# Two layers on eight cores: final rows without SyncE's pacing, mask pieces and squares earlier, outputs ahead of stalled loads

## What was changed

The pacing table is emptied. The load of a tile's second-product rows (`load_z`) is split from that of its x1 rows; for tiles 8 to 10 it comes behind tile 7's outputs. Mask pieces 10 and 11 get buffers of their own in the third ring slot and are issued ahead of the third narrow columns; ScalarE's sums over them come one or two tiles earlier, and the last narrow columns wait for the sum over piece 11. Pieces 40 to 63 are issued and summed earlier among the wide jobs (16 pieces with the job of index 6, the last 8 with that of index 7). The 64 squares begin at output 42 instead of 58 and end at output 116 instead of 121; the means that they need are written ahead of the mask of the third columns.

```diff
--- before.py
+++ after.py
@@ -103,7 +103,7 @@
 
 
 
-PACE = {2: (7, 11), 3: (7, 15), 4: (6, 11), 5: (6, 15), 6: (5, 11), 7: (5, 15)}
+PACE = {}
 NCA = 10
 NCB = 8
 
@@ -253,7 +253,10 @@
 FIRST_UNIT = units_of("a", JA[0])
 
 
-SQUARES = {58 + n: n for n in range(4 * NT)}
+AHEAD = {5: (32, 8), 6: (40, 16), 7: (56, 8)}
+
+
+SQUARES = {42 + 2 * n if n < 12 else 53 + n: n for n in range(4 * NT)}
 
 
 def host_layouts(W, mask, baseW, gateW, loraA, loraB):
@@ -382,8 +385,9 @@
     def mpiece(q):
         if q < 8:
             return xT[:, 8 * D + q * 2048:8 * D + (q + 1) * 2048]
-        if q == 10:
-            return misc[:, 8320:10368]
+        if q in (10, 11):
+            z = 2 * SLOT + (q - 10) * 2048
+            return ring[:, z:z + 2048]
         return reg[:, (q % 2) * 2048:(q % 2 + 1) * 2048]
 
     wsum = reg[:, 0:1024].bitcast(F32)
@@ -425,7 +429,7 @@
 
     s_w = [sem(f"s_w{i}") for i in range(5)]; s_wa = sem("s_wa")
     s_n = [sem(f"s_n{i}") for i in range(NARROW)]
-    s_m = pair("s_m"); s_m10 = sem("s_m10"); s_lb = pair("s_lb")
+    s_m = pair("s_m"); s_mw = pair("s_mw"); s_lb = pair("s_lb")
     s_x = [sem(f"s_x{i}") for i in range(NT)]
     s_me = [sem(f"s_me{i}") for i in range(8)]
     s_st = [sem(f"s_st{i}") for i in range(4)]; s_id = sem("s_id")
@@ -465,12 +469,12 @@
     NPIECE = 64
 
     def piece_sem(q):
-        return s_me[q] if q < 8 else s_m10 if q == 10 else s_m[q % 2]
+        return s_me[q] if q < 8 else s_mw[q - 10] if q in (10, 11) else s_m[q % 2]
 
     def piece_count(q):
-        if q == 10:
+        if q in (10, 11):
             return 16
-        return 16 * (q // 2 - (4 if q % 2 == 0 and q > 10 else 3))
+        return 16 * (q // 2 - (4 if q > 11 else 3))
 
     def wait_mask(eng, q):
 
@@ -487,7 +491,7 @@
                 for q in range(q0, q0 + n):
                     if q in (8, 9):
                         g.wait_ge(c_wm, 1)
-                    if q >= 11:
+                    if q >= 12:
                         wait_mask(g, q - 2)
                     g.dma_start(mpiece(q), mk[q // 8][:, (q % 8) * 2048:
                                                       (q % 8 + 1) * 2048]
@@ -503,6 +507,8 @@
 
             def columns(c):
 
+                if c == 3:
+                    wait_mask(g, 11)
                 g.dma_start(wslot(c), wtn[c - 1]).then_inc(s_n[c], 16)
 
             def weights(item, dst, src):
@@ -551,9 +557,8 @@
                 token_rows(t)
             mask_of(8, 1)
             token_rows(NT - 1)
-            mask_of(9, 1)
+            mask_of(9, 3)
             columns(2)
-            mask_of(10, 2)
             mask_of(12, 4)
             columns(3)
             mask_of(16, 8)
@@ -561,12 +566,9 @@
             a_piece(JA[4], 1)
             mask_of(24, 8)
             a_piece(JA[5], 0)
-            made = 32
             for j in range(5, len(JA)):
                 a_piece(JA[j], 1)
-                if made < NPIECE:
-                    mask_of(made, 8)
-                    made += 8
+                mask_of(*AHEAD.get(j, (0, 0)))
                 if j + 1 < len(JA):
                     a_piece(JA[j + 1], 0)
             weights(AG_ITEM[0], wslot(AG_ITEM[0], KC * AGW), ag)
@@ -642,8 +644,12 @@
                     sy.wait_ge(c_mm, CNT.mm_of["b", PACE[t][0] * SW, PACE[t][1]])
                 if t == 0:
                     wait_store(sy, CNT.store_of["b", G0[-1]])
+                sy.dma_start(fx(t), x1s[t]).then_inc(s_fx[t % 3], 16)
+                if t < 8:
+                    load_z(t)
+
+            def load_z(t):
                 c = 0 if t < 8 else 2 * SW
-                sy.dma_start(fx(t), x1s[t]).then_inc(s_fx[t % 3], 16)
                 wait_store(sy, CNT.store_of["b", t])
                 sy.dma_start(fz(t)[:, c:], stg["b"][t][:, c:]
                              ).then_inc(s_z[t % 3], 16)
@@ -659,6 +665,8 @@
                                  fo(n)).then_inc(s_out[OUT[n][0]], 16)
                 if t + 3 < NT:
                     load_final(t + 3)
+                for r in ((8, 9, 10) if t == 7 else (t + 3,) if 7 < t < NT - 3 else ()):
+                    load_z(r)
             for n in range(2 * NT - 4, 2 * NT):
                 b, uses = OUT[n]
                 sy.wait_ge(s_out[b], 16 * (uses + 1))
@@ -846,7 +854,7 @@
             mask_sums(4)
             mask_sums(5)
             after = {1: [6, 7], CNT.mm_of["a", 0, 15]: [8], CNT.mm_of["a", NW, 12]: [9],
-                     CNT.mm_of["a", NW, 15]: [10, 11]}
+                     CNT.mm_of["a", NW, 13]: [10], CNT.mm_of["a", NW, 14]: [11]}
             for kind, job, tiles in steps():
                 if kind == "tg":
                     tg += 1
@@ -1251,24 +1259,22 @@
             masked(JA[1], 0)
             for t in range(2, NT):
                 centred(t)
+            v.wait_ge(c_xs, NT)
+            v.tensor_scalar(S("nm0", 0, NT), S("xs", 0, NT), -1.0 / D, None,
+                            ALU.mult).then_inc(c_nm, 1)
             mask_set(8, 4)
             masked(JA[2], 0)
             mask_of(12, 4)
             masked(JA[3], 0)
-            v.wait_ge(c_xs, NT)
-            v.tensor_scalar(S("nm0", 0, NT), S("xs", 0, NT), -1.0 / D, None,
-                            ALU.mult).then_inc(c_nm, 1)
             mask_of(16, 8)
             masked(JA[4], 0)
             masked(JA[4], 1)
             mask_of(24, 8)
             masked(JA[5], 0)
-            made = 32
             for j in range(5, 10):
                 masked(JA[j], 1)
-                if made < NPIECE:
-                    mask_of(made, 8)
-                    made += 8
+                if j in AHEAD:
+                    mask_of(*AHEAD[j])
                 masked(JA[j + 1], 0)
             between(0)
             between(1)
```

## The computation

```python
def layer_a(x, W, mask):              # x: 16384 x 4096, W: 4096 x 4096
    on = blocks_of_32x32(mask).sum() > 0
    return layernorm(x) @ (W * on).T  # a 32x32 block is kept or zeroed whole
def layer_b(x, base_W, gate_W, A, B): # 28 experts of rank 8, top 2
    h = x @ A.T
    return x @ base_W.T + (h * gates(x @ gate_W.T) * 2.0) @ B
x1 = x + layernorm(layer_a(x, W, mask))
y = x1 + layernorm(layer_b(layernorm(x1), base_W, gate_W, A, B))
```

## Where the time went without the edit

| | before |
|---|---|
| median of 3 runs | 2063.41 us |
| profiled execution | 2059.52 us, span 2058.0 us (core 0; the eight cores 2043.0 to 2058.0) |
| TensorE busy | 1919.0 us (93%) |
| VectorE busy | 761.0 us (37%) |
| ScalarE busy | 534.1 us (26%) |
| DMA, mean of the span | 178 GB/s, 366.46 MB |
| chain that ended last | TensorE 80%, DMA 12%, VectorE 3% |
| granted TensorE clock, core 0 | 0.984 of full |

### Profiler output for the unedited kernel

How to read it: one execution, slowest core, us unless ns; L and a number is a source line. 1 busy time by engine, 2 the same in 40 slices (tenths; PEclk the granted TensorE clock), 3 DMA queues, 4 the chain that set the end, 5 groups by cost and what they waited for, 6 DMA issues and landing times.

```text
span 2058.0 us, 27985 instructions; the slowest of 8 cores (2043.0 to 2058.0 us)
## 1 busy us (share of the span) xinstructions
PE 1919.0 (93%) x10406; PEld 1011.4 (49%) x10562; DVE 761.0 (37%) x1537; ACT 534.1 (26%) x1401; POOL 90.5 (4%) x170
## 2 busy tenths in 40 slices
PE   0697999999999899799999999999999999999896
PEld 0586885444444344344564444444456444444342
DVE  6575443332233248676077771000005132100155
ACT  0223222434243231222311232221121112211244
POOL 3100000000010000000000000000000000000000
PEclk9998999999999999899999999999999999999998
DMA  9998999997899978987759994355514988648895
GB/s 153 170 168 146 161 158 204 215 201 179 153 201 199 185 211 225 254 214 168 178 132 204 262 265 104 83 108 102 103 44 122 238 235 232 169 84 166 220 301 205
DMA packets 95606, 366.46 MB, mean 178 GB/s; under 512 B 10736, under 2 KB 45552, under 8 KB 77168
## 3 DMA queue, kind: packets, MB, share of 16 engines
q0 software_dynamic: 23904, 167.47, 48.5%
q1 hardware_dynamic: 32400, 165.72, 24.8%
q10 hardware_dynamic: 39168, 31.47, 4.9%
HBM read 450.30 MB, written 81.79 MB: 259 GB/s over the span
## 4 chain that ended last, share of the span: by engine, by line
PE 80%; DMA 12%; DVE 3%; issue 2%; ACT 1%; another core or an unknown queue 1%; DVEq 0%; SPq 0%; POOL 0%; ACTq 0%; POOLq 0%
PE ps L777 73%; DMA misc<-x 6%; PE ps L754 3%; PE ps L789 3%; DMA ring<-bw 2%; DMA x1s<-xT 2%; DMA misc<-wt 1%; PE ps L741 1%; DMA stga<-evs 1%; DVE xT L1117 1%; DMA xT<-stga 1%; DVE misc L1021 0%; DVE bst L1121 0%; DVE misc L1113 0%
## 5 line engine op out<-in xcount | busy, mean ns | idle before, releaser
L777 PE MATMUL ps<-ring,xT 128*128 128x512 bf16 (+1 forms) x7924 | 1599.4, 359 | 52.8 <-DVE ring L979 35.6
L777 PEld LDWEIGHTS ps<-ring,xT 128*128 128x128 bf16 x8064 | 789.3, 98 | 834.6 <-issue 55.0
L896 ACT ACTIVATE evs<-ps 128x512 bf16<-128x512 f32 (+1 forms) x272 | 147.6, 543 | 1037.1 <-PE ps L789 602.8
L777 PE MATMUL ps<-misc,xT 128*128 128x257 bf16 (+1 forms) x1015 | 173.8, 329 | 22.5 <-DMA xT<-xp 11.5
L954 DVE TENSOR_REDUCE msum<-reg 128x2 f32<-128x2048 bf16 x52 | 118.8, 2286 | 161.9 <-DMA reg<-mk 161.9
L898 ACT ACTIVATE ps<-ps 128x512 f32<-128x512 f32 (+1 forms) x288 | 155.8, 541 | 0.0
L777 PEld LDWEIGHTS ps<-misc,xT 128*128 128x128 bf16 x1024 | 101.2, 99 | 91.8 <-issue 23.1
L827 ACT ACTIVATE junk<-misc,sst 128x1024 bf16<-128x1024 f32 x64 | 73.5, 1148 | 238.3 <-DMA misc<-x 227.3
L979 DVE TENSOR_SCALAR ring<-ring,bm 128x512 bf16<-128x512 bf16 (+1 forms) x264 | 74.1, 359 | 163.8 <-DMA ring<-wtw 152.4
L1147 DVE COPY sst<-ps 128x28 f32<-128x28 f32 x16 | 3.0, 186 | 349.0 <-PE ps L754 348.9
L1217 DVE TENSOR_SCALAR misc<-xT,sst 128x2048 f32<-128x2048 bf16 x16 | 20.5, 1283 | 283.2 <-DMA y<-misc 283.1
(11 more groups left out here) (110 smaller groups left out, 629.3 us busy)
## 6 DMA issues: line engine op xcount, KB each, us to landing
misc<-x SPq DMA_DIRECT2D x128, 512.0 KB, 10.2
ring<-bw POOLq DMA_DIRECT2D x29, 2048.0 KB, 16.9
ring<-wtw POOLq DMA_DIRECT2D x15, 2048.0 KB, 24.5
reg<-mk POOLq DMA_DIRECT2D x55, 512.0 KB, 9.5
y<-misc SPq DMA_DIRECT2D x24, 1024.0 KB, 12.1
xT<-xp POOLq DMA_DIRECT2D x32, 512.0 KB, 79.2
xT<-stga SPq DMA_DIRECT2D x16, 1024.0 KB, 12.5
x1s<-xT SPq DMA_DIRECT2D x16, 1024.0 KB, 18.6
```

Of the source, the lines that this page charges most:

```text
L777: ins = pe.matmul(b[:, 0:ow], lhsT(t, k), w[:, (k - k0) * sw:(k - k0) * sw + ow], start=(k == 0), stop=(k == KC - 1 and not low))
L896: sc.activation(out, p, AF.Copy, accum_out=acol[:, col:col + 1])
```

## Measured

Run time went down by 1.3%.

The changed kernel takes 2034.34 us (median of 4 runs) against 2062.76 us of the kernel before beside it: a ratio of 0.9868, 95% interval 0.9834 to 0.9901. By this ratio that is 27 us less, with 20 to 34 us inside the interval. In some executions the cores of one die show a lower granted clock (0.81 to 0.94 instead of 0.97 and more) and the kernel takes 2154 to 2419 us; all times and ratios here are of the other executions.

The account below looks back on a forecast made before the run. TensorE was taken to bound the kernel, 1919.0 us busy of 2058.0, so only its gaps could be won: 5 + 8 + 7 + 6 + 3 = 29, less 2, is 27 us off 2063.4, giving 2036 us, range 2024 to 2048.

Parts of the forecast that it names:

- moving the outputs away returns the wait: At the end, beside the last weights: two tiles' outputs moved out of SyncE's queue there should return 6 of 6.56 us.
- 2 us against it: Final rows: 2 us set against the gains for denser final rows beside weights loads.
- strongest danger: From 1590 us: unpaced final rows saturate DMA, weights come 5 to 8 us late in five jobs; 2070 us, slower 0.05.
- The first wait: TensorE's gap before the third narrow columns, waiting for their mask: two more buffers and earlier sums return 5 of 13.34 us.
- The second wait: TensorE's gap for weights that GpSimd issued behind eight mask pieces: these a job earlier return all 8 of 7.99 us.
- The third wait: TensorE's 14.27 us gap, 12.30 us of it for a slow x1 store that weights loads still disturb: 7 us back.
- the four waits: TensorE's gaps that the change can touch: 13.34, 7.99, 14.27 and 6.56 us, 42.2 us together.
- the last wait: TensorE's 6.56 us gap at the end, for the last weights, which took 23.48 us: 6 us back.
- slower matmuls behind waits: After the gaps, 16 matmuls take 5.10 us against 3.62: some 3 us more to gain.

## Afterwards

### Why the prediction was right

**The main cause.** The time fell mostly because two tiles' outputs, and the x1 rows of two later tiles that are loaded behind them, no longer run beside the last weights. Before, they stood in SyncE's in-order queue behind a load that waits until about 1900 us for a store; SyncE's transfers (5.7 MB within 30 us) then ran beside the 2 MB of weights, and TensorE waited 6.6 to 13.7 us for those, 10.1 on the mean core. With the queue reordered the wait is 0 on every core. With that order put back alone the mean wait was 10.4 us and the time 0.9942 of the kernel before; the order alone, in the kernel before, gave 0.9928, 15 us, where the whole change, run beside it, gave 24 us. No run separates the outputs from the x1 rows: the new order moves both. The forecast said that moving the outputs away returns the wait; that was right, and its size, 6 of 6.56 us, was too small because it was read on core 0, which had the shortest of the eight.

The transfer itself shows how. This is the DMA view of the kernel before from 1915 to 1945 us (queues: packets, MB, share of 16 engines; issues: count, KB, us to landing):

```profile
q1 hardware_dynamic: 865, 5.70, 49.9%
q0 software_dynamic: 288, 2.36, 42.9%
...
ring<-bw POOLq DMA_DIRECT2D x1, 2048.0 KB, 23.5
y<-misc SPq DMA_DIRECT2D x2, 1024.0 KB, 20.9
xT<-x1s SPq DMA_DIRECT2D x1, 1024.0 KB, 21.8
```

and these of the changed kernel, 1897 to 1927 us:

```profile
ring<-bw POOLq DMA_DIRECT2D x1, 2048.0 KB, 14.4
```

The same 2 MB land in 14.4 us instead of 23.5 (over the eight cores 13.4 to 14.7 us instead of 23.5 to 30.6). The Trainium skill, in "DMA: Bandwidth & Descriptors", section "Queues, rings and completion order", says that each DMA engine takes turns between the queues that have work for it; the trace agrees in that both are served at once, with 49.9% of the engines' time for SyncE's queue and 42.9% for GpSimd's in that stretch of the kernel before.

**Taking the pacing off: neither a cost nor a gain in the waits.** The forecast set 2 us against it, and its strongest danger was weights that come late beside denser final rows. Between 1560 and 1960 us the weights did land later, in 21.4 to 22.9 us (the cores' medians) instead of 16.2 to 17.2, but from 1500 us on no core of the changed kernel waited for them. With the pacing put back alone the kernel had about the waits of the changed kernel run again: 0 at the end in both, 7.9 and 10.1 us near 660 us. Their times, 0.9907 and 0.9885 of the kernel before, have overlapping intervals; a few us either way are not excluded.

**The first wait: the size right, the reason half right.** Forecast were 5 us of 13.3; measured 13.7 to 8.7 us on the mean core. The forecast had ScalarE's sums, held up by its stores, end the rest. On core 7 the sums were done 9 us earlier, at 188.75 us; the rest is the columns, which now stand behind two more mask pieces in GpSimd's queue (the forecast counted one) and land at 195.1 us instead of 185.6. The two buffers and the earlier sums were not put back alone, but the six kernels that have them wait 7.5 to 8.7 us here and the two that do not 12.0 and 13.7.

**The second wait: nearly gone, also with either of two parts taken out, and with a new wait ahead of it.** The step "with these a job earlier I count all 8 us" named mask pieces 40 to 63 alone, issued and summed earlier; the change also squares the rows of x earlier. On the mean core the wait was 5.4 us before and 0.3 after. With these mask pieces put back and the squares early it is 1.4 us, with the squares put back and the mask pieces early 0.7, with neither part 5.4 and 7.8. So neither is needed for most of it. Whether each would be enough without the rest of the change is not shown, as both of these kernels also have the new buffers for mask pieces 10 and 11 and the shorter first wait.

Both together delay the weights of the job before: with early masks and early squares TensorE waited 1.0 us there in the first run and 7.9 to 10.1 in three later ones, with the squares late 3.0, with the masks in their old places 0. So the early mask pieces, which the forecast counted as 8 us of gain, can put a wait at 650 us in place of the one at 700. In time, three kernels run side by side bear on it: with the squares put back 2040.7 to 2043.0 us, with the mask pieces put back 2036.6 to 2039.1, and with only the pacing put back, so that both are early, 2047.7 to 2054.5. If the pacing is worth nothing, as the waits say, the pair cost 8 to 10 us there; without the pacing this was not run side by side.

**The third wait.** Forecast were 7 us back of 14.27, as a slow x1 store would still disturb it. It went wholly on core 0. But only two of the eight cores had one (mean 2.4 us), and waits near 950 us rose from 1.3 to 2.7 us. The forecast's reason, early squares that let VectorE start its rows earlier, is not needed for it: early squares took away VectorE's wait for its first stored row (2.8 to 9.6 us with the squares put back), but with the squares put back alone no core's TensorE waited between 730 and 900 us either. Nor was there a wait with any other part put back alone, and with the order alone it was 4.7 us; which part removed it stays open.

**The sum.** 27 us were forecast and 27 measured, partly by luck. The terms were read on core 0, where the four waits made 42.2 us and the discounts brought 27. On the mean core the waits from 195 us on fell by 20.3 us, from 35.0 to 14.7: the last wait gave 10.1 us and not 6, the first its 5, but the second and third, counted as 15, gave 7.4, and longer waits near 650 and 950 us took 2.3 back. The mean span fell by 23.2 us. The 2.9 us that the waits leave are near the 3 us that the forecast set for slower matmuls behind waits (5.10 us for 16 against 3.62), and TensorE's mean busy time fell by 3.7. Core 0, the slowest before, gained 40.9 us; what ends the kernel now is another core, which gained 14.5.

### What to carry to other kernels

In an in-order queue, look for what is ready but stands behind something that waits: the outputs here cost nothing while they were held, and 10 us when they, and the loads behind them, were let go beside the one transfer that counted. Read a wait on all cores before it goes into a sum, since the slowest core of one run is not the slowest after the change. Two remedies for the same wait should be tried one at a time: with mask pieces or squares back in their old places most of it stayed away, and together they put a new one in front.

### What the runs showed that was not expected

The same program's waits differ much from run to run where the DMA engines are full (99% busy on core 5 from 560 to 660 us in both executions): the changed kernel waited 0 to 4.8 us per core near 650 us in one execution and 2.5 to 19.6 us in another, and its ratio to the kernel before was 0.9868 and 0.9885. And transfers of weights that took a third longer (21.4 against 16.2 us) caused no wait, as the pieces are issued early: in the changed kernel one of the second product at 1588.27 us, for matmuls that begin some 29 us later.
